# Attention times v with two matmuls per block instead of three: the high part of v against both parts of the probabilities side by side

## The chip, the cores and the metric

One core of one Trainium2 chip runs the whole program. The metric is the device time of one execution in microseconds (us), lower is better. TensorE does the matmuls, VectorE, ScalarE and GpSimd the elementwise work, and SyncE issues the DMAs.

## The reference

One transformer layer with layer norm ahead of each part. x has 2048 rows of 256; there are 16 heads of 128 columns and causal masking; the second part is a sum of 8 products, which is a product with the sum of 8 factors.

```python
x = x + attn(layernorm(x), W_K, W_Q, W_V, W_O)
x = x + (einsum('btd,rde->bte', layernorm(x), factors) / sqrt(rank) + bias)
# attn, per head i:
k, q, v = W_K[i] @ x, W_Q[i] @ x, W_V[i] @ x
scores = q @ k.T                       # masked above the diagonal
z = softmax(scores / sqrt(256)) @ v
out = W_O @ z                          # summed over heads
```

## The kernel before

Every F32 operand of a large product is split in two F16 parts, a high part (the rounded value) and a low part (what is left), and a product is three matmuls into one F32 sum: high by high, high by low, low by high. The sequence is cut into 16 tiles of 128 rows. A *slot* k is one tile of one head, so 256 slots; the order of the tiles within a head is the list ORDER (9, 6, 8, 7, 15, 0, 14, 1, 13, 2, 12, 3, 10, 5, 11, 4), large and small by turns. All engines run through the slots in the same order, each with its own instruction queue, and meet at semaphores.

In slot k TensorE makes the scores of slot k (`scores`, L626 to L628), then the *pieces* of the next head that the slot has (`piece`: 512 columns of k, q or v, L503 and L514, into the single bank m_ps; or the small "max" and "spread" products that find the scale of the weights of a head), then the product with v of slot k - 6 in two halves (`values`, L574 to L576), and between the halves the product with W_O of slot k - 7 (`output`, L639 to L641). `values` has one block per 128 keys up to the diagonal: tile t has t + 1. A piece waits until VectorE and ScalarE have taken the piece before it out of the bank. Pieces lie at fixed places in a head, IN_SLOT: k at 0, 3, 6, 8, q at 1, 5, 7, 9, "max" at 4, "spread" at 10, v at 11, 13, 14, 15. They are made one head ahead ("max" and "spread" two heads), so the last heads lack them.

ScalarE makes the high part of a piece, the exponentials (`exponentials`, L768) and the high part of the probabilities, p_hi; GpSimd makes p_lo. SyncE turns both with DMA transposes into pt_hi and pt_lo, several slots ahead of their use.

VectorE in slot k: the row maximum of the scores with the mask added on the diagonal block (`row_max`, L944 to L960), in place 2 also the largest weight of a head (`head_amax`, L806), the low part of the slot's piece (`piece_lo`: L846, or top and top_diag, L828 and L830, for "max"), the sum into the accumulator of slot k - 7 (`accumulate`, L969), then `z_parts` (L980 to L986): it takes z of slot k - 6 out of PSUM in two F16 parts. z and the output of one slot share a PSUM bank, and two banks take turns (`z_bank`, `o_bank`).

Of the kernel before, what the change touches and what calls it, by code (L numbers as in the profile page):

```python
# [7 lines left out]
ALU = mybir.AluOpType  # L8
ACT = mybir.ActivationFunctionType
AX = mybir.AxisListType  # L10
F32 = mybir.dt.float32
F16 = mybir.dt.float16
# [4 lines left out]
P = 128  # L17
# [11 lines left out]
def preln_attention_ffn(nc, x, weights, factors, bias, out):  # L29
    S, D = x.shape[1], x.shape[2]  # L30
    H, Dh = weights.shape[0], weights.shape[1]
    R = factors.shape[0]
    QT = S // P
# [57 lines left out]
    P_PAIRS, T_PAIRS = 2, 4  # L91
# [4 lines left out]
    def z_down(t):  # L96
        return 2.0 ** -(15 + int(np.ceil(np.log2((t + 1) * P))))

    def tile_of(k):
        return ORDER[k % QT]  # L100

    def head_of(k):
        return k // QT

    def par(k):
        return k % 2

    def hpar(k):
        return head_of(k) % 2

    def exists(k):
        return 0 <= k < TILES

    def columns(k):

        a = (tile_of(k - 1) + 1) * P if k % 2 else 0
        return slice(a, a + (tile_of(k) + 1) * P)

    def p_place(k):
        return (k // 2) % P_PAIRS  # L120

    def t_place(k):
        return (k // 2) % T_PAIRS

    def last_of_pair_before(k, pairs):

        return (k // 2 - pairs) * 2 + 1 if k % 2 == 0 else -1

    def tiles(k):
        return k + 1  # L130
# [7 lines left out]
    def transposed(k):  # L138

        return 16 * (k // T_SLOTS + 1)  # L140

    def split_by_act(n):

        return sum(p[0] in "kqv" for p in PIECES[:n])

    def after(what, h, c):
        return PIECES.index((what, h, c)) + 1
# [19 lines left out]
    def run_slots(slot):  # L167
        for k in range(TILES + LAG_OUT):
            slot(k)
# [14 lines left out]
    with ExitStack() as ctx:  # L184
        def sb(name, shape, dt):
            return ctx.enter_context(nc.sbuf_tensor(name, shape, dt))
# [4 lines left out]
        def sem(name):  # L191
            return ctx.enter_context(nc.semaphore(name))
# [12 lines left out]
        v_hi = sb("v_hi", [P, 2, QT, P], F16)  # L205
        v_lo = sb("v_lo", [P, 2, QT, P], F16)
        prob = sb("prob", [P, P_PAIRS, PAIR], F32)
        p_hi = sb("p_hi", [P, P_PAIRS, PAIR], F16)
        p_lo = sb("p_lo", [P, P_PAIRS, PAIR], F16)
        pt_hi = sb("pt_hi", [P, T_PAIRS, QT + 1, P], F16)  # L210
        pt_lo = sb("pt_lo", [P, T_PAIRS, QT + 1, P], F16)
        z_hi = sb("z_hi", [P, 2, P], F16)
        z_lo = sb("z_lo", [P, 2, P], F16)
        ident32 = sb("ident32", [P, P], F32)
        mask32 = sb("mask32", [P, P], F32)
        spread32 = sb("spread32", [P, P], F32)
# [38 lines left out]
        zo_ps = [z_ps[:, :], o_ps[:, :]]  # L255
        x_ps = [zo_ps, [s_ps[:, 3, :], s_ps[:, 4, :]], zo_ps, zo_ps]

        def z_bank(k):

            return zo_ps[par(k)][:, 0:P]  # L260

        def o_bank(k):
            return zo_ps[par(k)][:, P:P + D]

        def w_part(buffer, h, j):
            return buffer[:, h % W_BUFS, j, :].rearrange("p (k h) -> p k h", k=KD)
# [63 lines left out]
        pt_lo_ready = [sem(f"pt_lo_ready{i}") for i in range(T_SLOTS)]  # L330
        pv_done = sem("pv_done")
        z_hi_ready = sem("z_hi_ready")
        z_lo_ready = sem("z_lo_ready")
        out_full = sem("out_full")
        acc_added = sem("acc_added")
# [26 lines left out]
        @block.sync  # L362
        def _(sp):
            def load_weights(h):
                if h > 0:
                    sp.wait_ge(w_scaled, h)
                sp.dma_start(w_raw[:, :, :], weights[h:h + 1].rearrange("i p j d -> p (i j) d")).then_inc(w_loaded, 16)

            for c in range(NC):
                if c == 1:  # L370
                    load_weights(0)
                sp.dma_start(acc[:, c * TPC:(c + 1) * TPC, :], x_dram[:, c * TPC:(c + 1) * TPC, :]).then_inc(x_loaded[c], 16)
            load_weights(1)
            sp.dma_start(f_raw[:, :, :, :].rearrange("p r k e -> p (r k) e"),
                         f_dram.rearrange("p r k e -> p (r k) e")).then_inc(f_loaded, 16)
            sp.dma_start(bias_row[:, :], bias.rearrange("(a d) -> a d", a=1).broadcast_to([P, D])).then_inc(f_loaded, 16)
            sp.wait_ge(consts_ready, CONSTS)

            def slot(k):
                kh = k - LAG_HI  # L380
                if exists(kh):
                    b0, n, old = columns(kh).start // P, tile_of(kh) + 1, last_of_pair_before(kh, T_PAIRS)
                    sp.wait_ge(p_hi_ready, tiles(kh))
                    if exists(old):
                        sp.wait_ge(pv_done, tiles(old))
                    sp.dma_start_transpose(pt_hi[:, t_place(kh), b0:b0 + n, :],
                                           p_hi[:, p_place(kh), columns(kh)]).then_inc(pt_hi_ready[kh % T_SLOTS], 16)
                    sp.wait_ge(p_lo_ready, tiles(kh))
                    sp.dma_start_transpose(pt_lo[:, t_place(kh), b0:b0 + n, :],
                                           p_lo[:, p_place(kh), columns(kh)]).then_inc(pt_lo_ready[kh % T_SLOTS], 16)  # L390
                if k in LOAD_AT:
                    load_weights(LOAD_AT[k])

            run_slots(slot)
            for i, t in enumerate(ORDER):
                sp.wait_ge(res_ready, i + 1)
                sp.dma_start(out_dram[:, t, :], res[:, t, :]).then_inc(stored, 16)
            sp.wait_ge(stored, 16 * QT)
# [77 lines left out]
        def _(pe):  # L476
            mm = nc.tensor.matmul
# [82 lines left out]
            def values(k, part):  # L560
                if not exists(k):
                    return
                hp, pt, n = hpar(k), t_place(k), tile_of(k) + 1
                b0 = columns(k).start // P
                if part == 0:
                    pe.wait_ge(pt_hi_ready[k % T_SLOTS], transposed(k))
                    pe.wait_ge(pt_lo_ready[k % T_SLOTS], transposed(k))
                    if k % QT == 0:
                        pe.wait_ge(piece_hi_done, split_by_act(after("v", head_of(k), NC - 1)))
                        pe.wait_ge(piece_lo_done, after("v", head_of(k), NC - 1))  # L570
                    if exists(k - 2):
                        pe.wait_ge(acc_added, tiles(k - 2))
                for b in (range(0, n // 2), range(n // 2, n))[part]:
                    mm(z_bank(k), v_hi[:, hp, b, :], pt_hi[:, pt, b0 + b, :], start=(b == 0), stop=False)  # L574
                    mm(z_bank(k), v_hi[:, hp, b, :], pt_lo[:, pt, b0 + b, :], start=False, stop=False)  # L575
                    last = mm(z_bank(k), v_lo[:, hp, b, :], pt_hi[:, pt, b0 + b, :], start=False, stop=(b == n - 1))  # L576
                if part == 1:
                    last.then_inc(pv_done, 1)

# [53 lines left out]
            def output(ko):  # L633
                if not exists(ko):
                    return
                pe.wait_ge(z_hi_ready, tiles(ko))
                pe.wait_ge(z_lo_ready, tiles(ko))
                zp, h = par(ko), head_of(ko)
                mm(o_bank(ko), z_hi[:, zp, :], wo_part(w_hi, h), start=True, stop=False)  # L639
                mm(o_bank(ko), z_hi[:, zp, :], wo_part(w_lo, h), start=False, stop=False)  # L640
                mm(o_bank(ko), z_lo[:, zp, :], wo_part(w_hi, h), start=False, stop=True).then_inc(out_full, 1)  # L641
# [150 lines left out]
        def _(dve):  # L792
            v = nc.vector
# [182 lines left out]
            def z_parts(kh, kv):  # L976
                zp = par(kv)
                if exists(kv):
                    dve.wait_ge(pv_done, tiles(kv))
                    v.tensor_scalar(z_hi[:, zp, :], z_bank(kv), z_down(tile_of(kv)), None, ALU.mult).then_inc(z_hi_ready, 1)  # L980
                if exists(kh):
                    dve.wait_ge(exp_done, tiles(kh))
                    v.reciprocal(row_rec[:, par(kh):par(kh) + 1], row_sum[:, par(kh):par(kh) + 1]).then_inc(rec_done, 1)
                if exists(kv):
                    dve.wait_ge(z_hi_ready, tiles(kv))
                    v.scalar_tensor_tensor(z_lo[:, zp, :], z_bank(kv), z_down(tile_of(kv)), z_hi[:, zp, :],  # L986
                                           ALU.mult, ALU.subtract).then_inc(z_lo_ready, 1)

            def normaliser(kh):
                if exists(kh):  # L990
# [54 lines left out]
```

## Time and profile before

| | before |
|---|---|
| median of 3 runs | 1126.09 us (1125.44 to 1127.45) |
| the profiled execution | 1125.72 us, of it the span of the trace 1123.8 us |
| TensorE busy | 1095.1 us, 97% |
| VectorE busy | 937.5 us, 83% |
| ScalarE busy | 761.9 us, 68% |
| GpSimd busy | 640.2 us, 57% |
| matmuls | 11742, each with a weight load |
| DMA | 159.40 MB, mean 142 GB/s |

The span runs from the first to the last instruction of the program in the trace; the profiled execution's time is 1.9 us longer. Busy shares are averages over the span. Matmuls overlap, so their printed durations (219 ns for 128 columns) are longer than the step from one to the next.

### The profile page before, as it was taken

To read this page: it belongs to the slowest core of one execution; us is meant where nothing else is said; L and a number is where in the kernel's file an instruction comes from. 1 tells how busy PE (TensorE), PEld (TensorE's weight loads), DVE (VectorE), ACT (ScalarE), POOL (GpSimd) and SP (SyncE) were. 2 spreads that over 40 slices of the span, in tenths; PEclk is the share of its full clock that TensorE was granted. 3 is DMA by queue.
4 is the path that set the end of the run, shared out by engine and by line. 5 is a ranking of instruction groups with operands and counts; after the bars stand their busy time and mean duration, and the time that the engine had idled before them with its cause. 6 is when DMAs were issued, how large, how long until landed. Compare 5 with 4: busy or idle time off the path is not lost.

```text
span 1123.8 us, 30257 instructions
## 1 busy us (share of the span) xinstructions
PE 1095.1 (97%) x11742; PEld 812.3 (72%) x11742; DVE 937.5 (83%) x2939; ACT 761.9 (68%) x1107; POOL 640.2 (57%) x377
## 2 busy tenths in 40 slices
PE   6799999999999999999999999999999999999998
PEld 4466677776877777786777768777686777768777
DVE  6687888888888888888888888888888888888896
ACT  5866576676767667676776767667676766766762
POOL 2345765465565655655555556456564655645674
PEclk9999999999999999999999999999999999999999
DMA  5387679788798979778898877979798896887885
GB/s 192 65 155 127 122 132 156 141 148 143 150 141 135 157 133 156 138 137 157 126 163 128 164 128 141 159 134 154 133 157 142 127 171 123 137 143 137 148 152 122
DMA packets 582508, 159.40 MB, mean 142 GB/s; under 512 B 574048, under 2 KB 580320, under 8 KB 582368
## 3 DMA queue, kind: packets, MB, share of 16 engines
q1 hardware_dynamic: 582368, 157.49, 80.0%
q8 instruction: 94, 1.54, 0.5%
q14 instruction: 46, 0.38, 0.1%
HBM read 12.71 MB, written 2.10 MB: 13 GB/s over the span
## 4 chain that ended last, share of the span: by engine, by line
PE 93%; DVE 4%; issue 1%; ACT 1%; DMA 1%; SPq 0%; DVEq 0%; ACTq 0%
PE m_ps L503 14%; PE s_ps L626 10%; PE s_ps L628 10%; PE s_ps L627 10%; PE z_ps L574 8%; PE z_ps L575 8%; PE z_ps L576 8%; PE m_ps L514 7%; PE o_ps L576 3%; PE o_ps L574 3%; PE o_ps L575 3%; PE o_ps L639 1%; PE o_ps L641 1%; PE o_ps L640 1%; PE z_ps L639 1%; PE z_ps L641 1%
## 5 line engine op out<-in xcount | busy, mean ns | idle before, releaser
L467 POOL TENSOR_TENSOR p_lo<-prob,p_hi 128x1280 f16<-128x1280 f32 (+15 forms) x256 | 573.1, 2253 | 439.6 <-ACT p_hi L757 439.6
L768 ACT ACTIVATE prob<-s_ps,exp_bias,c_score 128x1280 f32<-128x1280 f32 (+15 forms) x256 | 322.7, 1260 | 91.4 <-DVE exp_bias L960 91.3
L576 PE MATMUL z_ps<-pt_hi,v_lo 128*128 128x128 f16 x1600 | 281.2, 219 | 0.0
L575 PE MATMUL z_ps<-pt_lo,v_hi 128*128 128x128 f16 x1600 | 281.2, 219 | 0.0
L574 PE MATMUL z_ps<-pt_hi,v_hi 128*128 128x128 f16 x1600 | 281.1, 219 | 0.0
L757 ACT CAST p_hi<-prob 128x1280 f16<-128x1280 f32 (+15 forms) x256 | 279.7, 1092 | 1.6
L944 DVE TENSOR_REDUCE max_left<-s_ps 128x1 f32<-128x1024 f32 (+7 forms) x240 | 232.9, 970 | 33.5 <-PE s_ps L628 30.7
L626 PE MATMUL s_ps<-k_hi,q_hi 128*128 128x512 f16 (+3 forms) x640 | 222.3, 347 | 2.7 <-issue 2.7
L627 PE MATMUL s_ps<-k_lo,q_hi 128*128 128x512 f16 (+3 forms) x640 | 222.3, 347 | 0.0
L628 PE MATMUL s_ps<-k_hi,q_lo 128*128 128x512 f16 (+3 forms) x640 | 219.8, 347 | 0.0
L574 PEld LDWEIGHTS z_ps<-pt_hi,v_hi 128*128 128x128 f16 x1600 | 157.5, 98 | 9.2 <-issue 0.2
L575 PEld LDWEIGHTS z_ps<-pt_lo,v_hi 128*128 128x128 f16 x1600 | 156.3, 98 | 8.2
L576 PEld LDWEIGHTS z_ps<-pt_hi,v_lo 128*128 128x128 f16 x1600 | 156.3, 98 | 0.0
L574 PE MATMUL o_ps<-pt_hi,v_hi 128*128 128x128 f16 x576 | 108.9, 219 | 0.2 <-DVE acc L969 0.2
L576 PE MATMUL o_ps<-pt_hi,v_lo 128*128 128x128 f16 x576 | 108.9, 219 | 0.0
L575 PE MATMUL o_ps<-pt_lo,v_hi 128*128 128x128 f16 x576 | 108.9, 219 | 0.0
L950 DVE CUSTOM_DVE_ANT_0 s_ps<-s_ps,mask,max_left 128x128 f32<-128x128 f32 x240 | 86.1, 359 | 22.9 <-DVE max_left L944 0.5
L677 ACT ACTIVATE k_hi<-m_ps 128x512 f16<-128x512 f32 x61 | 36.4, 597 | 100.4 <-PE m_ps L503 100.4
L628 PEld LDWEIGHTS s_ps<-k_hi,q_lo 128*128 128x128 f16 x640 | 62.5, 98 | 57.8
L626 PEld LDWEIGHTS s_ps<-k_hi,q_hi 128*128 128x128 f16 x640 | 62.5, 98 | 49.9 <-issue 3.3
L627 PEld LDWEIGHTS s_ps<-k_lo,q_hi 128*128 128x128 f16 x640 | 62.5, 98 | 45.3
L677 ACT ACTIVATE q_hi<-m_ps 128x512 f16<-128x512 f32 x60 | 35.8, 597 | 68.0 <-PE m_ps L503 68.0
(162 smaller groups left out, 2168.7 us busy)
## 6 DMA issues: line engine op xcount, KB each, us to landing
w_raw<-in_weights SPq DMA_DIRECT2D x16, 512.0 KB, 4.4
pt_hi<-p_hi SPq DMA_TRANSPOSE x256, 3.8
pt_lo<-p_lo SPq DMA_TRANSPOSE x256, 3.7
acc<-in_L_attn_x SPq DMA_DIRECT2D x4, 512.0 KB, 7.0
f_raw<-in_L_ffn_factors SPq DMA_DIRECT2D x1, 2048.0 KB, 9.0
out_x<-f_raw SPq DMA_DIRECT2D x16, 128.0 KB, 1.8
bias_row<-in_L_ffn_bias SPq DMA_DIRECT2D x1, 128.0 KB, 8.9
```

The source lines that it names most:

```text
L467: nc.gpsimd.tensor_tensor(out=p_lo[:, p_place(k), columns(k)], in0=prob[:, p_place(k), columns(k)], in1=p_hi[:, p_place(k), columns(k)], o ...
L503: last = mm(to, w_part(wt, h, "qk".index(what))[:, kd, :], xt[:, kd, c * BANK:(c + 1) * BANK], start=(n == 0), stop=(n == 3 * KD - 1))
L574: mm(z_bank(k), v_hi[:, hp, b, :], pt_hi[:, pt, b0 + b, :], start=(b == 0), stop=False)
L575: mm(z_bank(k), v_hi[:, hp, b, :], pt_lo[:, pt, b0 + b, :], start=False, stop=False)
L576: last = mm(z_bank(k), v_lo[:, hp, b, :], pt_hi[:, pt, b0 + b, :], start=False, stop=(b == n - 1))
L626: mm(s_ps[:, b0 + b, 0:w], q_hi[:, hp, tq], k_hi[:, hp, ks], start=True, stop=False)
L627: mm(s_ps[:, b0 + b, 0:w], q_hi[:, hp, tq], k_lo[:, hp, ks], start=False, stop=False)
L628: last = mm(s_ps[:, b0 + b, 0:w], q_lo[:, hp, tq], k_hi[:, hp, ks], start=False, stop=True)
L757: nc.scalar.copy(p_hi[:, p_place(k), columns(k)], prob[:, p_place(k), columns(k)]).then_inc(p_hi_ready, 1)
L768: nc.scalar.activation(prob[:, p_place(k), columns(k)], s_ps[:, :, :].rearrange("p b n -> p (b n)")[:, b0 * BANK:b0 * BANK + w], ACT.Exp, ...
L944: v.tensor_reduce(max_left[:, one], s_flat[:, 0:left], AX.X, ALU.max).then_inc(max_done, 1)
L950: v.tensor_tensor_reduce(out=s_flat[:, w - P:w], in0=s_flat[:, w - P:w], in1=mask32[:, :], scale=1.0, scalar=max_left[:, one] if left > 0 ...
```

## The change

pt_hi and pt_lo become one tile pt, in which the high and the low part of a block lie side by side, so the transposes write every other block of 128. A block of `values` becomes two matmuls: v_hi by both parts at once, 256 columns, into two column ranges of the bank (high by high in the first, high by low in the second), and v_lo by the high part, 128 columns, which adds to the second range. z in the bank is now 256 columns wide instead of 128, and the output has the columns behind it. `z_parts` has one more VectorE operation: z_hi from the first range, z_rest (F32) as what z_hi leaves of it, and z_lo as z_rest plus the second range, with a wait between the last two. The mask stays where it was.

```diff
-        pt_hi = sb("pt_hi", [P, T_PAIRS, QT + 1, P], F16)
-        pt_lo = sb("pt_lo", [P, T_PAIRS, QT + 1, P], F16)
+        pt = sb("pt", [P, T_PAIRS, QT + 1, 2, P], F16)
+        z_rest = sb("z_rest", [P, 2, P], F32)
...
-            return zo_ps[par(k)][:, 0:P]
+            return zo_ps[par(k)][:, 0:2 * P]
...
-            return zo_ps[par(k)][:, P:P + D]
+            return zo_ps[par(k)][:, 2 * P:2 * P + D]
...
-                    sp.dma_start_transpose(pt_hi[:, t_place(kh), b0:b0 + n, :],
+                    sp.dma_start_transpose(pt[:, t_place(kh), b0:b0 + n, 0, :],
...
-                    sp.dma_start_transpose(pt_lo[:, t_place(kh), b0:b0 + n, :],
+                    sp.dma_start_transpose(pt[:, t_place(kh), b0:b0 + n, 1, :],
...
-                    mm(z_bank(k), v_hi[:, hp, b, :], pt_hi[:, pt, b0 + b, :], start=(b == 0), stop=False)
-                    mm(z_bank(k), v_hi[:, hp, b, :], pt_lo[:, pt, b0 + b, :], start=False, stop=False)
-                    last = mm(z_bank(k), v_lo[:, hp, b, :], pt_hi[:, pt, b0 + b, :], start=False, stop=(b == n - 1))
+                    mm(z_bank(k), v_hi[:, hp, b, :], pt[:, tp, b0 + b, :, :].rearrange("p s q -> p (s q)"),
+                       start=(b == 0), stop=False)
+                    last = mm(z_bank(k)[:, P:2 * P], v_lo[:, hp, b, :], pt[:, tp, b0 + b, 0, :], start=False, stop=(b == n - 1))
...
-                    v.tensor_scalar(z_hi[:, zp, :], z_bank(kv), z_down(tile_of(kv)), None, ALU.mult).then_inc(z_hi_ready, 1)
+                    v.tensor_scalar(z_hi[:, zp, :], z_bank(kv)[:, 0:P], z_down(tile_of(kv)), None, ALU.mult).then_inc(z_hi_ready, 1)
...
-                    v.scalar_tensor_tensor(z_lo[:, zp, :], z_bank(kv), z_down(tile_of(kv)), z_hi[:, zp, :],
-                                           ALU.mult, ALU.subtract).then_inc(z_lo_ready, 1)
+                    v.scalar_tensor_tensor(z_rest[:, zp, :], z_bank(kv)[:, 0:P], z_down(tile_of(kv)), z_hi[:, zp, :],
+                                           ALU.mult, ALU.subtract).then_inc(z_rest_ready, 1)
+                    dve.wait_ge(z_rest_ready, tiles(kv))
+                    v.scalar_tensor_tensor(z_lo[:, zp, :], z_bank(kv)[:, P:2 * P], z_down(tile_of(kv)), z_rest[:, zp, :],
+                                           ALU.mult, ALU.add).then_inc(z_lo_ready, 1)
```

TensorE at place 5 of a middle head, before: the last score matmul, the piece q of six matmuls, the first half of `values` (two blocks) and the first output matmuls.

```order
L628 MATMUL s_ps<-k_hi,q_lo 128x128
L503 MATMUL m_ps<-xt_hi,w_hi 128x512 x2
L503 MATMUL m_ps<-xt_lo,w_hi 128x512 x2
L503 MATMUL m_ps<-xt_hi,w_lo 128x512 x2
L574 MATMUL o_ps<-pt_hi,v_hi 128x128
L575 MATMUL o_ps<-pt_lo,v_hi 128x128
L576 MATMUL o_ps<-pt_hi,v_lo 128x128
L574 MATMUL o_ps<-pt_hi,v_hi 128x128
L575 MATMUL o_ps<-pt_lo,v_hi 128x128
L576 MATMUL o_ps<-pt_hi,v_lo 128x128
L639 MATMUL z_ps<-w_hi,z_hi 128x256
```

The same place in the changed kernel, where lines are one higher:

```order
L629 MATMUL s_ps<-k_hi,q_lo 128x128
L504 MATMUL m_ps<-xt_hi,w_hi 128x512 x2
L504 MATMUL m_ps<-xt_lo,w_hi 128x512 x2
L504 MATMUL m_ps<-xt_hi,w_lo 128x512 x2
L575 MATMUL o_ps<-pt,v_hi 128x256
L577 MATMUL o_ps<-pt,v_lo 128x128
L575 MATMUL o_ps<-pt,v_hi 128x256
L577 MATMUL o_ps<-pt,v_lo 128x128
L640 MATMUL z_ps<-w_hi,z_hi 128x256
```

Each block has one row less; what stands ahead of and behind the blocks is as it was. VectorE at place 4 of a middle head, before, from the end of the piece "max" to the end of the slot (out_scale is the factor for a later accumulation):

```order
L830 TENSOR_SCALAR top_diag<-ident,top 128x4
L969 SCALAR_TENSOR_TENSOR acc<-o_ps,out_scale,acc 128x256
L980 TENSOR_SCALAR z_hi<-z_ps 128x128
L983 RECIPROCAL row_rec<-row_sum 128x1
L986 SCALAR_TENSOR_TENSOR z_lo<-z_ps,z_hi 128x128
L992 TENSOR_SCALAR out_scale<-row_rec,c_out 128x1
```

And in the changed kernel:

```order
L831 TENSOR_SCALAR top_diag<-ident,top 128x4
L970 SCALAR_TENSOR_TENSOR acc<-o_ps,out_scale,acc 128x256
L981 TENSOR_SCALAR z_hi<-z_ps 128x128
L984 RECIPROCAL row_rec<-row_sum 128x1
L987 SCALAR_TENSOR_TENSOR z_rest<-z_ps,z_hi 128x128
L990 SCALAR_TENSOR_TENSOR z_lo<-z_ps,z_rest 128x128
L996 TENSOR_SCALAR out_scale<-row_rec,c_out 128x1
```

z_rest stands where z_lo stood, and z_lo has moved one row down, with out_scale and the next slot behind it.

## Rows read from the trace of the kernel before

**Rows 1.** The page: TensorE's busy time, and the chain's shares by engine.
```profile
PE 1095.1 (97%) x11742; PEld 812.3 (72%) x11742; DVE 937.5 (83%) x2939; ACT 761.9 (68%) x1107; POOL 640.2 (57%) x377
...
PE 93%; DVE 4%; issue 1%; ACT 1%; DMA 1%; SPq 0%; DVEq 0%; ACTq 0%
```

**Rows 2.** Timeline, TensorE, half a product: start, duration, instruction, [idle before].
```profile
617.50 0.22 PE L574 MATMUL z_ps<-pt_hi,v_hi 128*128 128x128 f16 x1
...
618.84 0.38 PE L626 MATMUL s_ps<-k_hi,q_hi 128*128 128x512 f16 x1
```

**Rows 3.** Timeline, TensorE, place 5 of head 8, then of head 14.
```profile
593.20 0.22 PE L628 MATMUL s_ps<-k_hi,q_lo 128*128 128x128 f16 x1
593.38 0.59 PE L503 MATMUL m_ps<-xt_hi,w_hi 128*128 128x512 f16 x2
...
594.67 0.22 PE L574 MATMUL o_ps<-pt_hi,v_hi 128*128 128x128 f16 x1
...
990.46 0.22 PE L628 MATMUL s_ps<-k_hi,q_lo 128*128 128x128 f16 x1
990.52 0.59 PE L503 MATMUL m_ps<-xt_hi,w_hi 128*128 128x512 f16 x2
```

**Rows 4.** Timeline, VectorE, places 1 to 4 of head 8.
```profile
580.32 0.69 DVE L846 SCALAR_TENSOR_TENSOR q_lo<-m_ps,q_hi 128x512 f16<-128x512 f32 x1 [0.26 <-ACT q_hi L677]
...
581.64 0.29 DVE L986 SCALAR_TENSOR_TENSOR z_lo<-o_ps,z_hi 128x128 f16<-128x128 f32 x1
581.85 0.20 DVE L992 TENSOR_SCALAR out_scale<-row_rec,c_out 128x1 f32<-128x1 f32 x1
...
585.98 0.20 DVE L992 TENSOR_SCALAR out_scale<-row_rec,c_out 128x1 f32<-128x1 f32 x1
586.10 1.08 DVE L944 TENSOR_REDUCE max_left<-s_ps 128x1 f32<-128x896 f32 x1
...
589.31 0.20 DVE L992 TENSOR_SCALAR out_scale<-row_rec,c_out 128x1 f32<-128x1 f32 x1
589.54 1.22 DVE L944 TENSOR_REDUCE max_left<-s_ps 128x1 f32<-128x1024 f32 x1
...
593.00 0.23 DVE L830 TENSOR_SCALAR top_diag<-ident,top 128x4 f32<-128x4 f32 x1
```

**Rows 5.** The chain in order of time: pieces at places 5, 6, next 5.
```profile
593.41 1.42 PE m_ps L503 x6
598.43 1.29 PE m_ps L503 x6
...
659.64 1.43 PE m_ps L503 x6
```

**Rows 6.** Groups of VectorE: busy us, mean ns of one, idle before.
```profile
L969 DVE SCALAR_TENSOR_TENSOR acc<-z_ps,out_scale,acc 128x256 f32<-128x256 f32 x128 | 60.8, 475 | 0.9 <-PE z_ps L641 0.8
...
L986 DVE SCALAR_TENSOR_TENSOR z_lo<-z_ps,z_hi 128x128 f16<-128x128 f32 x128 | 37.3, 291 | 0.1
...
L957 DVE TENSOR_SCALAR max_all<-max_right,max_diag 128x1 f32<-128x1 f32 x112 | 24.0, 214 | 4.0
```

**Rows 7.** Waits, whole run: us in total, times, longest.
```profile
DVE q_lo L846 <- ACT q_hi L677: 35.8, 61, 1.7
DVE max_left L944 <- PE s_ps L628: 30.7, 70, 1.3
DVE v_lo L846 <- ACT v_hi L677: 28.9, 47, 1.2
DVE z_hi L980 <- PE z_ps L576: 24.8, 56, 0.9
```

**Rows 8.** Waits from 1034 us to the end.
```profile
DVE max_left L944 <- PE s_ps L628: 2.4, 5, 0.8
...
PE o_ps L639 <- DVE z_lo L986: 0.4, 1, 0.4
```

**Rows 9.** The page: DMA queue, packets, MB, share of 16 engines.
```profile
q1 hardware_dynamic: 582368, 157.49, 80.0%
```

More of the change, by code:

```diff
@@ L332, in preln_attention_ffn @@
         z_hi_ready = sem("z_hi_ready")
+        z_rest_ready = sem("z_rest_ready")
         z_lo_ready = sem("z_lo_ready")
@@ L562, in values @@
                     return
-                hp, pt, n = hpar(k), t_place(k), tile_of(k) + 1
+                hp, tp, n = hpar(k), t_place(k), tile_of(k) + 1
                 b0 = columns(k).start // P
```

## Prediction

> **What bounds the kernel now.** First the busy times and the chain that ended last: TensorE is busy 97% of the span and holds 93% of the chain [rows 1]. The first thing to see is that TensorE is nearly always the one that others wait for. The second view is TensorE's own timeline, to get the pitch of a matmul, since the printed durations overlap: in one half of a product with v, 24 matmuls of 128 columns start between 617.50 and 618.84, so one costs 1.34/24 = 55.8 ns [rows 2]. The six matmuls of 512 columns in the piece at 593.38 end in the next start at 594.67, 215 ns each [rows 3]. Between these, cost per column is (215 - 55.8)/384 = 0.415 ns, and a matmul of 256 columns should take 55.8 + 128 x 0.415 = 109 ns.
>
> Then the places where TensorE does stand still. Within one head of 16 slots I call slot k's position k mod 16 its place. At place 5 the three short score matmuls are followed by the piece q, whose bank the piece "max" of place 4 used before; it waits for VectorE's top_diag. In head 8 the piece starts 0.18 us behind the last score matmul (593.20, 593.38), where back to back it would be 0.06, as in head 14, which has no "max" (990.46, 990.52) [rows 3]. So 0.12 us per head is already a wait for VectorE: top_diag ends at 593.00 + 0.23 = 593.23, and the start follows 0.15 later [rows 3, 4]. The chain shows the same: the piece of place 5 takes 1.42 to 1.43 us there, the other k and q pieces 1.29, and it comes back every 66.23 us in twelve heads (2 to 13) [rows 5]; head 1 has its own, longer wait for top_diag. I read this as the weak point: TensorE is the bound, but once per head its clock is set by VectorE, with no slack left.
>
> Third view, VectorE's timeline behind that top_diag. VectorE last waits in earnest at place 1, for q_hi (0.26 us, 580.32). From there to top_diag at 593.00 it runs through the rest of place 1, places 2 (with the head's amax) and 3, and the row maximum of place 4, without a printed wait [rows 4]. One wait is hidden in starts: at place 4 max_left starts 0.23 us behind out_scale (589.31, 589.54), where at place 3 the same pair takes 0.12 (585.98, 586.10). So that stretch has about 0.11 us to give, no more.
>
> **The change, part by part.** *TensorE.* Per block of keys three matmuls (3 x 55.8 = 167.4 ns) become one of 256 and one of 128 columns (109 + 55.8 = 164.8): 2.6 ns less. The columns are the same, 384; only one start per block goes. There are 16 x (1 + ... + 16) = 2176 blocks, so TensorE saves 5.7 us in all, 0.5%; that is the whole possible gain. Nothing between 0 and this was measured for 256 columns reading two halves of one tile; the nearest rows are those two sizes.
>
> *VectorE.* z_hi stays, the old z_lo becomes z_rest, and a third operation over 128 columns of PSUM is added in each of 256 slots. It has to wait for z_rest, which stands right ahead of it. A z_lo takes 291 ns; a VectorE operation that waits for the one right ahead stands idle 4.0 us/112 = 36 ns first [rows 6]. So each slot gets 0.327 us longer, and z_lo is that much later. The bounds: at least 0.21 us, the step from z_lo to what follows it now (581.64, 581.85) [rows 4], if the wait cost nothing; at most 0.51, if F32 in and out cost as much as accumulate's 475 ns for 256 columns, the nearest row with both [rows 6], plus the 36 ns. I take 0.327, since z_lo has the shape and its F16 partner is the only difference. The Trainium skill's page "VectorE: DVE Perf Modes" (section on the TRN2 errata) counts 120 cycles plus one per element at 0.96 GHz for PSUM to SBUF, an estimate of 258 ns; by that the sum below would be some 4 us smaller. The rows have 291 for this shape, and they decide.
>
> *What it meets.* In a whole run VectorE waits 35.8 + 30.7 + 28.9 + 24.8 = 120 us for TensorE and ScalarE [rows 7], and 256 x 0.327 = 84 us is asked for. On the average it fits; at place 4 it does not. Between q_lo at place 1 and top_diag at place 4 lie the z parts of places 1, 2 and 3: 3 x 0.327 = 0.98 us. 0.11 of it vanishes in the hidden wait, 0.87 arrives at top_diag, and the piece at place 5, which has no slack, starts 0.87 later. Queued behind that piece on TensorE is all the rest: the product of place 5, the output matmuls, the next scores. After it VectorE finds waits again (q_lo at place 5 and so on) and catches up. In return TensorE gets from one such piece to the q piece of the next head's place 1 with 103 of the 136 blocks of a head (slots of places 1 to 4 multiply the other 33, in VectorE's shadow): 103 x 2.6 ns = 0.27 us saved. Per head: 0.87 - 0.27 = +0.60 us, and twelve periods lie between the wait of head 1 and that of head 13: **+7.2 us**.
>
> *The ends.* Up to head 1's wait the savings (0.3 us) and one to two uncovered operations stand against each other: +0.3 (0 to 0.6). From head 13's wait to the last head there is no "max" piece and TensorE is the bound: 239 blocks, -0.6 us. In the last head and the tail (slots 240 to 262) there are no pieces and VectorE is close to the bound: 22 added operations are 7.2 us. Its largest wait there is 2.4 us for TensorE's scores, and TensorE itself waits for z_lo [rows 8]. With its smaller waits and the overlapped starts I estimate 6.4 us; were all of that free cover, 0.8 us would be left, and were none, 7.2. Some of the score matmuls that it waits for are themselves behind exponentials whose bias VectorE makes, so about half: **+3.5**.
>
> *DMA and the rest.* The transposes have the same number, size and queue order; only the step between destination blocks doubles. I cost this at nothing, with the queue at 80.0% of the 16 engines [rows 9]. z and output share a bank as before.
>
> Sum: 0.3 + 7.2 - 0.6 + 3.5 = +10.4 us on the profiled execution's 1125.7, which is 1136.1; the median of the runs is 0.4 above the profiled one. I say **1136 us**, 0.9% slower. With 0.21 per operation the per-head term is 0.63 - 0.11 - 0.27 = 0.25, 3.0 us over twelve, and with the small end of the others (0, -0.6, 0.8) the sum is +3.2: 1129. With 0.51 it is 1.53 - 0.38 = 1.15, 13.8 us, and with 0.6, -0.6 and 5.5 the sum is +19: 1145.
>
> **The rivals.** *The added operation is hidden* (the other side): VectorE's 120 us of waits cover 84, TensorE's 5.7 us come through, 1120 us. It would need 0.98 us of slack between places 1 and 4; the rows show 0.11, and it decides only if the stretch gives up some 0.7 us more. Against it speaks the 0.12 that TensorE waits there today. Chance 0.08.
> *The two cancel*: the operation costs about 0.2 us, the tail absorbs nearly all of it, and the result lies within 0.2% (2.3 us, about what a measurement can tell from none) of 1126. Chance 0.10.
> *VectorE becomes the bound throughout*: each wait it has now moves along with it, because q_hi and the scores are themselves late; 15 heads x 16 x 0.327 = +78 us, 1204. For it: exponentials of large tiles follow exp_bias directly. Against it: the four groups [rows 7] end on work that TensorE paces, directly or through ScalarE. Chance 0.03.
> *The transposes slow down* with the doubled step in the destination: from packets a quarter longer on, 80.0% becomes 100% [rows 9], and each further tenth adds some 90 us: 1216 at 35%. The packets of one block land in the same pattern as now, so I give it 0.04. The Trainium skill, "DMA: Bandwidth & Descriptors" (Latency and other measured facts), has 261 GB/s for transposes with a non-contiguous middle dimension against 350 to 400 for contiguous ones, which is this direction.
> *My forecast*, the wait at place 5 and the tail, has 0.75.
>
> Slower is 0.75 + 0.03 + 0.04 = 0.82, no change 0.10, faster 0.08. The range 1128 to 1143 takes in the low bound and nearly the high one, and leaves out rivals at 1120, 1204 and 1216, about 0.15 in all, and a little of the forecast's own end.
>
> **What would show it.** TensorE: 2176 matmuls fewer, 109 ns from a 256-column one to the next. Place 5: the piece starts 1.1 us behind the score matmuls (0.06 + 0.12 + 0.87 + 33 x 2.6 ns), and the chain repeats every 66.8 us, not 66.23. VectorE: 256 x 0.291 = 75 us busier, shorter waits for q_hi and v_hi. The tail: longer waits of the output matmuls for z_lo. DMA share about 79%. I am wrong if that piece starts as promptly as now, or if waits for VectorE show at other places as well.

## The result: 1.0% slower

The changed kernel takes 1138.06 us (median of 4 runs, 1136.28 to 1139.65), the kernel before 1126.62 us in 4 runs beside it (1125.44 to 1127.45). The ratio is 1.0105, with a 95% interval of 1.009 to 1.012. The profiled execution took 1137.91 us, 1136.0 of it the span. Runs of one kernel differ by some 1.5 us with the mean granted clock of TensorE: of 29 later runs of the kernel before, 14 took 1125.56 to 1126.27 us at 0.997 to 0.998 of full speed, and 15 took 1127.24 to 1127.52 us, all but one at 0.995.

First the page of the changed kernel: busy times, the chain that ended last by engine and then by line, and the DMA queue (packets, MB, share of 16 engines).

```profile
PE 1094.3 (96%) x9566; PEld 784.0 (69%) x9566; DVE 1003.4 (88%) x3195; ACT 767.1 (68%) x1107; POOL 640.3 (56%) x377
...
q1 hardware_dynamic: 582368, 157.49, 76.9%
...
PE 73%; DVE 20%; issue 3%; ACT 2%; POOL 1%; DMA 0%; DVEq 0%; ACTq 0%; POOLq 0%
```

TensorE is as busy as before with 2176 matmuls fewer, in a span that is 12 us longer. What has changed is the chain [rows 1]: VectorE holds 20% of it instead of 4%. Nothing became much slower; at some places the kernel now runs at VectorE's pace.

The waits of the whole run say where (us in total, times, longest). VectorE's four rows answer to [rows 7]; the two of TensorE are new among the longer ones:

```profile
DVE q_lo L847 <- ACT q_hi L678: 21.5, 61, 1.7
DVE v_lo L847 <- ACT v_hi L678: 16.6, 43, 1.2
...
PE m_ps L504 <- DVE top_diag L831: 11.6, 13, 1.2
...
DVE z_hi L981 <- PE z_ps L577: 10.1, 42, 0.8
DVE max_left L945 <- PE s_ps L629: 9.0, 19, 2.7
...
PE z_ps L640 <- DVE z_lo L990: 2.1, 4, 1.4
```

VectorE's four waits have fallen from 120 to 57 us, so most of the added operation did go into waits, as the averages allowed. Against that stand two waits of TensorE for VectorE: 11.6 us for top_diag in 13 heads (1.2 of it, in head 1, was there before), and 2.1 us for z_lo, in the last head (0.6 before).

TensorE's timeline at place 5 of head 8 (start, duration, instruction, and idle before), to be read beside [rows 3]:

```profile
598.62 0.22 PE L629 MATMUL s_ps<-k_hi,q_lo 128*128 128x128 f16 x1
599.70 0.59 PE L504 MATMUL m_ps<-xt_hi,w_hi 128*128 128x512 f16 x2 [0.86 <-DVE top_diag L831]
```

and VectorE's timeline ahead of it, beside [rows 4]: the parts of z at place 3, then the row maximum and top_diag of place 4.

```profile
595.22 0.29 DVE L987 SCALAR_TENSOR_TENSOR z_rest<-o_ps,z_hi 128x128 f32<-128x128 f32 x1
595.55 0.29 DVE L990 SCALAR_TENSOR_TENSOR z_lo<-o_ps,z_rest 128x128 f16<-128x128 f32 x1
595.75 0.20 DVE L996 TENSOR_SCALAR out_scale<-row_rec,c_out 128x1 f32<-128x1 f32 x1
595.88 1.21 DVE L945 TENSOR_REDUCE max_left<-s_ps 128x1 f32<-128x1024 f32 x1
...
599.33 0.23 DVE L831 TENSOR_SCALAR top_diag<-ident,top 128x4 f32<-128x4 f32 x1
```

The step from z_rest to z_lo is 0.33 us, which is what each slot got longer. max_left now follows out_scale after 0.13, where it was 0.23: the small hidden slack is used up. The piece starts 1.08 us behind the score matmul, before 0.18. In the chain, beside [rows 5], this piece comes back after 66.79 us:

```profile
599.70 1.46 PE m_ps L504 x6
604.74 1.29 PE m_ps L504 x6
...
656.52 1.21 DVE amax L807
666.49 1.46 PE m_ps L504 x6
```

amax of place 2, 10 us ahead of the piece, is now a link of the chain: from the end of place 1 to place 5 the end of the kernel hangs on VectorE. Before, no link of VectorE stood there.

### The profile page after: what moved, and what is told of

It is laid out like the page before. It is cut to its first block, busy times and chain, and to the rows that moved or that the text cites. A ratio compares the mean times of both kernels' runs of the same rounds, so it can differ in the third digit from the quotient of the medians.

```text
span 1136.0 us, 26161 instructions
## 1 busy us (share of the span) xinstructions
PE 1094.3 (96%) x9566; PEld 784.0 (69%) x9566; DVE 1003.4 (88%) x3195; ACT 767.1 (68%) x1107; POOL 640.3 (56%) x377
## 3 DMA queue, kind: packets, MB, share of 16 engines
q1 hardware_dynamic: 582368, 157.49, 76.9%
## 4 chain that ended last, share of the span: by engine, by line
PE 73%; DVE 20%; issue 3%; ACT 2%; POOL 1%; DMA 0%; DVEq 0%; ACTq 0%; POOLq 0%
PE m_ps L504 13%; PE z_ps L575 12%; PE s_ps L627 8%; PE s_ps L629 8%; PE s_ps L628 8%; PE m_ps L515 7%; PE z_ps L577 6%; DVE max_left L945 5%; PE o_ps L575 4%; DVE acc L970 2%; PE o_ps L577 2%; DVE s_ps L951 2%; DVE amax L807 1%; DVE max_right L956 1%; DVE z_lo L990 1%
## 5 line engine op out<-in xcount | busy, mean ns | idle before, releaser
L575 PE MATMUL z_ps<-pt,v_hi 128*128 128x256 f16 x1600 | 291.4, 273 | 0.3 <-DVE acc L970 0.3
L577 PE MATMUL z_ps<-pt,v_lo 128*128 128x128 f16 x1600 | 277.7, 219 | 0.0
L575 PEld LDWEIGHTS z_ps<-pt,v_hi 128*128 128x128 f16 x1600 | 157.7, 99 | 24.7 <-issue 0.5
L577 PEld LDWEIGHTS z_ps<-pt,v_lo 128*128 128x128 f16 x1600 | 156.5, 98 | 8.2
L575 PE MATMUL o_ps<-pt,v_hi 128*128 128x256 f16 x576 | 120.8, 273 | 1.3 <-DVE acc L970 1.3
L577 PE MATMUL o_ps<-pt,v_lo 128*128 128x128 f16 x576 | 108.0, 219 | 0.0
L504 PE MATMUL m_ps<-xt_hi,w_hi 128*128 128x512 f16 x242 | 71.9, 379 | 15.6 <-DVE top_diag L831 11.6
L956 DVE TENSOR_REDUCE max_right<-s_ps 128x1 f32<-128x128 f32 (+6 forms) x112 | 76.9, 686 | 0.0
L678 ACT ACTIVATE v_hi<-m_ps 128x512 f16<-128x512 f32 x62 | 36.8, 594 | 57.6 <-PE m_ps L515 57.5
```

Source lines behind the costliest of these rows:

```text
L504: last = mm(to, w_part(wt, h, "qk".index(what))[:, kd, :], xt[:, kd, c * BANK:(c + 1) * BANK], start=(n == 0), stop=(n == 3 * KD - 1))
L575: mm(z_bank(k), v_hi[:, hp, b, :], pt[:, tp, b0 + b, :, :].rearrange("p s q -> p (s q)"), start=(b == 0), stop=False)
L577: last = mm(z_bank(k)[:, P:2 * P], v_lo[:, hp, b, :], pt[:, tp, b0 + b, 0, :], start=False, stop=(b == n - 1))
L678: nc.scalar.mul(dst, bank(i), QKV_DOWN).then_inc(piece_hi_done, 1)
```

## The experiments

All ratios are against the kernel before, run beside each on the same chip, with 95% intervals. Its medians there were 1127.32 us (runs 1 to 4), 1127.41 (5 to 8) and 1127.24 (9 to 12), so microseconds of different groups compare to some tenths only, and a ratio can differ from the quotient of two medians by 0.0005. "Period" is the distance of two heads' pieces behind top_diag (heads 8 and 9), "wait" TensorE's sum for top_diag at those pieces in all heads.

| kernel | median us (runs) | ratio | period us | wait us |
|---|---|---|---|---|
| before | 1126.62 (4) | | 66.23 | 1.2 |
| changed | 1138.06 (4) | 1.0105 [1.009, 1.012] | 66.79 | 11.6 |
| 1 third operation left out | 1122.09 (4) | 0.9958 [0.9942, 0.9974] | 65.92 | 1.2 |
| 2 before, with the operation | 1141.89 (4) | 1.0133 [1.0116, 1.0150] | 67.05 | 10.6 |
| 3 left out at places 1 to 3 | 1126.38 (10) | 0.9997 [0.9987, 1.0006] | 65.92 | 1.4 |
| 4 left out at the other places | 1137.30 (4) | 1.0088 [1.0070, 1.0106] | 66.80 | 11.7 |
| 5 left out from slot 240 on | 1132.84 (4) | 1.0050 [1.0037, 1.0064] | 66.78 | 11.6 |
| 6 changed, "max" moved | 1138.56 (4) | 1.0098 [1.0084, 1.0111] | 66.86 | 8.2 |
| 7 before, "max" moved | 1134.34 (5) | 1.0058 [1.0045, 1.0071] | 66.81 | 7.7 |
| 8 as 6, old product at the end | 1134.62 (5) | 1.0062 [1.0048, 1.0076] | 66.86 | 8.1 |
| 9 old product where it is tight | 1124.37 (11) | 0.9979 [0.9971, 0.9988] | 65.97 | 1.3 |
| 10 as 6, top_diag in columns | 1130.25 (5) | 1.0033 [1.0020, 1.0046] | 66.21 | 0.3 |
| 11 as 7, top_diag in columns | 1125.05 (11) | 0.9981 [0.9972, 0.9989] | 66.11 | 0.3 |
| 12 as 8, top_diag in columns | 1126.94 (12) | 1.0002 [0.9993, 1.0010] | 66.22 | 0.3 |

**1 and 2: the two halves of the change apart.** The theory is that of the prediction: two matmuls for three save some 5 us, and the third VectorE operation costs about 15. The rival is that the wide matmuls or the new layout of the transposes cost the time. In run 1:

```diff
-                    v.scalar_tensor_tensor(z_rest[:, zp, :], z_bank(kv)[:, 0:P], z_down(tile_of(kv)), z_hi[:, zp, :],
-                                           ALU.mult, ALU.subtract).then_inc(z_rest_ready, 1)
-                    dve.wait_ge(z_rest_ready, tiles(kv))
-                    v.scalar_tensor_tensor(z_lo[:, zp, :], z_bank(kv)[:, P:2 * P], ...
+                    v.scalar_tensor_tensor(z_lo[:, zp, :], z_bank(kv)[:, 0:P], z_down(tile_of(kv)), z_hi[:, zp, :],
+                                           ALU.mult, ALU.subtract).then_inc(z_lo_ready, 1)
```

> The changed kernel without its third VectorE operation: z_lo is z of the first column range minus z_hi, as before, and the second range (high by low products) is left out of the result. TensorE does all matmuls of the change. Theory (the third operation on VectorE is the whole loss, two matmuls per block are worth about 2.5 ns a block): the wait at place 5 falls back to 0.12 + 0.09 us, the head's period to 66.23 - 0.27 = 65.96 us, and the time to 1121 to 1124 us, below before. Rival (the wide matmul or the strided destination of the transposes costs something itself): at or above before, 1126 us or more, and the step behind a 256-column matmul over 112 ns or a larger DMA share.

Run 2 does the reverse with the kernel before: z_lo goes to z_rest, and a dependent operation of the same shape makes z_lo from it.

> The kernel before, three matmuls and all, with one more VectorE operation of the same shape in z_parts that waits for the one ahead of it (z_rest in F32, then z_lo = 0 x z + z_rest). Theory: the wait at place 5 as in the changed kernel, period 66.23 + 0.87 = 67.1 us, tail +3.7, no savings: 1139 to 1143 us, some 4 us above the changed kernel. Rival (VectorE has enough waits to cover it): 1126 us.

Measured: 1122.09 us, 0.42% faster than before, and 1141.89 us, 1.33% slower. The two matmuls alone bring a saving; the operation alone costs 1.33% of 1127, 15 us, and brings the wait for top_diag with it (10.6 us in 13 heads). The halves add up: -0.42 and +1.33 make +0.91, where the change has +1.05 [0.9, 1.2]. The rival falls.

**3 and 4: where the operation costs.** Of 256 of these operations, run 3 leaves out the 39 at places 1, 2 and 3 of heads 1 to 13, run 4 the 169 at the other places of these heads (z's second range is left out of z_lo there).

```diff
+            def skip_third(k):
+                return 1 <= k // QT <= 13 and k % QT in (1, 2, 3)       # run 4: not in (1, 2, 3)
...
+                    if skip_third(kv + LAG_PV):
+                        v.scalar_tensor_tensor(z_lo[:, zp, :], z_bank(kv)[:, 0:P], ...
+                        return
```

> The changed kernel with the third operation left out at places 1, 2 and 3 of heads 1 to 13 alone (39 of 256 slots; there the second range is left out of z). Theory (only these three places lie ahead of top_diag): the wait at place 5 falls to about 0.2 us, the period from 66.8 to about 65.9 us, 12 periods give 10 to 12 us: 1126 to 1128 us. Rival (each added operation costs alike, VectorE being the bound): 39 of 256 of the loss, 2 to 3 us: 1135 to 1136 us.

> The counterpart: the third operation stays at places 1, 2 and 3 of heads 1 to 13 and is left out at the other 13 places of these heads (169 of 256 slots). Theory: period still 66.8 us, 1136 to 1139 us, as the changed kernel. Rival (each added operation costs alike): two thirds of the loss gone, 1128 to 1131 us.

This is the test of the whole argument, and it is clear: without the 39 operations the time falls by 11.7 us, as much as the change had cost (ratio 0.9997, no difference from before), and taking away 169 others changes nothing that can be measured (1.0088 against 1.0105, the intervals overlap). The chain of run 3, in which the period is 659.47 - 593.55 = 65.92, and then its wait for top_diag:

```profile
593.55 1.45 PE m_ps L504 x6
...
659.47 1.45 PE m_ps L504 x6
```
```profile
PE m_ps L504 <- DVE top_diag L831: 1.4, 2, 1.2
```

and the wait of run 4, unchanged from the full change:

```profile
PE m_ps L504 <- DVE top_diag L831: 11.7, 13, 1.2
```

**5: the tail.** The operation is left out from slot 240 on, with the same edit and k >= (H - 1) * QT.

> The changed kernel without the third operation in slots 240 and later (the last head and the tail; 22 of 256, there the second range is left out of z). Theory (the tail is VectorE's and pays 3.5 to 3.7 us for it): 1134 to 1135 us, the heads before unchanged at a period of 66.8 us. Rival (the tail is hidden, and all the loss is at place 5): 1137 to 1139 us, as the changed kernel.

1132.84 us, 5.2 below the changed kernel and below the 1134 to 1135 expected. With the 11.7 of run 3 this makes 16.9, where leaving out all 256 operations brought 16.0 (run 1), so these two places are the whole cost. Part of that is saving: with the shorter product and no third operation the stretch is below before's. In the profiles, from the end of the exp_bias of slot 240 to the end, it is 84.9 us before, 88.3 changed, 84.1 here. TensorE's wait for z_lo is back to its earlier 0.6 us:

```profile
PE z_ps L640 <- DVE z_lo L991: 0.6, 1, 0.6
```

**6 to 8: a repair that failed.** If VectorE is late at place 5 because it has too much to do in places 2 to 4, moving work away should help. The edit does "max" at place 2 and amax at place 0, from head 2 on:

```diff
+    IN_SLOT_MOVED = {2 if p == 4 else p: what for p, what in IN_SLOT.items()}
...
-        return {2: 9}.get(h, (h - 2) * QT + 2)
+        return {2: 9, 3: 18}.get(h, (h - 2) * QT)
```

Run 6 does it to the changed kernel, run 7 to the kernel before, run 8 to the changed kernel with three matmuls and two operations from slot 240 on.

> The changed kernel, complete, with the work ahead of top_diag moved: from head 2 on the piece max at place 2 instead of 4, and amax at place 0 instead of 2. Theory: no piece waits behind a late top_diag any more, TensorE paces the head, period 66.23 - 0.12 - 0.34 = 65.8 us, 12 periods give 12 us: 1125 to 1127 us. Rival (the added operations would only make the next place wait, VectorE being full): 1132 us or more.

> The kernel before with the same move. Theory: it loses only its 0.12 us of wait per head, 12 x 0.12 = 1.5 us: 1124.5 to 1126 us. Rival (the move is worth 12 us by itself): 1115 us.

> The changed kernel with that move, complete, and with three matmuls per block and one operation less for the z parts that VectorE takes from slot 240 on. Theory: both losses gone, the savings of some 2000 blocks left: 1121.5 to 1124 us, below the kernel before. Rival (the tail was hidden): as the one with the move alone.

All three miss: 1138.56, 1134.34, 1134.62. Run 8 confirms the tail once more (3.9 below run 6), but the move brings nothing to the changed kernel, and costs 7 us in the kernel before. Run 7's own timeline shows why: GpSimd's operations around the "max" of a head (two back to back in one row), and VectorE's top_diag.

```profile
520.05 4.47 POOL L469 TENSOR_TENSOR p_lo<-prob,p_hi 128x1280 f16<-128x1280 f32 x2 [4.00 <-ACT p_hi L759]
...
522.70 1.85 DVE L832 TENSOR_SCALAR top_diag<-ident,top 128x4 f32<-128x4 f32 x1
```

top_diag, four columns, lasts 1.85 us in the place of 0.23, and ends at 524.55, 0.03 us after GpSimd's operation (520.05 + 4.47 = 524.52). So it is in each of 12 heads (1.83 to 1.85), and in run 6 too (1.24 to 1.26, again to the end of GpSimd's). At its old place in the kernel before, in heads 2 to 13, top_diag starts when GpSimd has 0.16 to 0.19 us to go, and shows 0.23 [rows 4]; only in head 1 does it meet a p_lo in the middle, and there it lasts 1.42 us, again to 0.03 us behind GpSimd's end. That is the longer wait of head 1, which the prediction had left unexplained. The theory that came out of the miss: a VectorE operation of this form, from SBUF to SBUF, can't run beside GpSimd's. Others can: exp_bias, one column, never lasted over 0.22 us, and w_scale, a reciprocal over four columns of F32 from SBUF to SBUF, lasted 164 to 169 ns in all 16 heads of the kernel before, 13 times wholly inside an operation of GpSimd. So four columns alone are not the condition. The Trainium skill, "SBUF — State Buffer" (SBUF: two separate sides), says that VectorE, in a mode that uses two ports, and GpSimd share a pair of SBUF ports as an exclusive lock, which the first to start holds for its whole instruction while the other blocks. By that rule top_diag, if it runs in such a mode, would not end before GpSimd's operation, and the trace agrees: it ends 0.03 us behind it.

**9 to 12: the repair again, and another.** Runs 10, 11 and 12 are 6, 7 and 8 with top_diag written a column at a time:

```diff
-                    v.tensor_scalar(top_diag[:, :], ident32[:, 0:4], top[:, 0:1], 1e-30,
-                                    ALU.mult, ALU.max).then_inc(piece_lo_done, 1)
+                    for j in range(4):
+                        last = v.tensor_scalar(top_diag[:, j:j + 1], ident32[:, j:j + 1], top[:, 0:1], 1e-30,
+                                               ALU.mult, ALU.max)
+                    last.then_inc(piece_lo_done, 1)
```

> The changed kernel, complete, with the maximum's piece at place 2 and amax at place 0 as in the run that moved them, and with the operation that writes top_diag (4 columns) written as four operations of one column each. Theory A (the move lost its gain because that one operation, which now starts beside a transfer of probabilities by GpSimd, lasted until GpSimd's operation ended, 1.25 us in the place of 0.23; an operation of one column, as exp_bias, never lasted over 0.22 us there): top_diag takes four times 0.15 to 0.2 us, ends 0.6 us after it starts, TensorE's wait for it falls from 8.2 us to under 2, the period from 66.85 to 65.9 to 66.2, the time from 1138.6 to 1126 to 1130. Rival B (amax at place 0 makes the parts of the product late, or the shape of the move itself costs the time): the time stays at 1136 or more.

> The kernel before with the same move and the four operations of one column. Theory A (GpSimd's operation held top_diag for 1.85 us): the 0.6 us per head that the move cost goes away: from 1134.3 to 1123 to 1127, period 65.9 to 66.2, top_diag's wait under 2 us. Rival B (the move itself costs): 1132 or more.

> The changed kernel with the move, the four one-column operations, and three matmuls and two operations on the product's parts in the last head and behind it. Theory A: 1134.6 less 12 periods of 0.75 to 0.95 us, 1122 to 1126, so 0.1 to 0.5 per cent faster than before. Rival B (the move itself costs): 1132 or more.

Run 9 leaves the order alone and takes the old product (three matmuls, two operations) where the rows say it is tight. It leaves nothing out of the result, so it also tests whether run 3 was fast only because it did less work.

```diff
+    def three(k):
+        return k + LAG_PV >= (H - 1) * QT or (k + LAG_PV) % QT in (1, 2, 3)
...
+                    if three(k):
+                        for w, half in ((v_hi, 0), (v_hi, 1), (v_lo, 0)):
+                            last = mm(z_bank(k)[:, 0:P], w[:, hp, b, :], pt[:, tp, b0 + b, half, :], ...
+                        continue
```

> The changed kernel, complete, with three matmuls per block and two operations on the product's parts where these parts fall in places 1 to 3 of a head or in the last head and behind it; elsewhere two matmuls and three operations. Theory (the third operation costs time at these slots alone, and the shorter product gives nothing back elsewhere but the 0.2 to 0.3 us per head that the period showed when those slots left it out): the product's savings and costs add up to 1121 to 1125 us, 0.3 to 0.5 per cent faster than before, with a period of 65.9 us in the chain and no wait for top_diag over 0.3 us. Rival (the run that left the operation out at places 1 to 3 was as fast as before because it left a range of work out, not because of where): three full matmuls in those slots put the time back to 1129 us or more.

The four columns settle it. The rows of top_diag by tile (times, minimum, median and longest in ns, first and last start), first of run 7, then of run 11:

```profile
L832 DVE TENSOR_SCALAR top_diag<-ident,top x16: 229/1836/1849, 8.9 to 923.6; 128x4 f32<-128x4 f32 x16
```
```profile
L833 DVE TENSOR_SCALAR top_diag<-ident,top x64: 203/205/215, 8.9 to 915.6; 128x1 f32<-128x1 f32 x64
```

No one-column operation is held, though 52 of the 64 lie wholly inside an operation of GpSimd. Run 11 is 9.3 us faster than run 7, run 10 8.3 faster than run 6, and run 12 7.7 faster than run 8; the waits for top_diag at the pieces fall to 0.3 us in all three. Run 10 came out 0.25 us above the window expected, and run 12 1 us: their period is 66.2, not the 65.92 of run 1. What holds most of the last 0.3 us per head stands in run 10's timeline at place 7 of head 8, first VectorE, then TensorE:

```profile
601.27 0.68 DVE L851 SCALAR_TENSOR_TENSOR k_lo<-m_ps,k_hi 128x512 f16<-128x512 f32 x1
```
```profile
601.66 0.27 PE L630 MATMUL s_ps<-k_lo,q_hi 128*128 128x256 f16 x1
601.77 0.27 PE L631 MATMUL s_ps<-k_hi,q_lo 128*128 128x256 f16 x1
602.10 0.59 PE L506 MATMUL m_ps<-xt_hi,w_hi 128*128 128x512 f16 x2
```

The score matmuls follow each other by 0.11 us, and the piece starts 0.22 later than that, 0.15 us behind the end of VectorE's k_lo of place 6, as it did behind top_diag. With three operations in each slot VectorE is now late at a later piece of the head: the move shifted part of the wait. Run 11, with two, does not wait there, and its period is 66.11.

Run 9 has the lowest median of those that leave nothing out, 1124.37 us, 0.2% faster than before [0.9971, 0.9988], where 0.3 to 0.5% had been expected; so run 3's gain came from where the operation was left out, not from less work. Its chain (period 659.91 - 593.94 = 65.97) and its waits are like those of run 3, with z_lo's as in run 5:

```profile
593.94 1.45 PE m_ps L507 x6
...
659.91 1.45 PE m_ps L507 x6
```
```profile
PE m_ps L507 <- DVE top_diag L839: 1.3, 2, 1.2
...
PE z_ps L648 <- DVE z_lo L996: 0.6, 1, 0.6
```

Run 11, which keeps the old product, moves "max" and writes top_diag in columns, gains the same (0.9981): it removes the 0.12 us per head for which TensorE waited in the kernel before, and 0.9 us of head 1's wait. Run 9 and run 11 are not told apart by their intervals.

## Why the prediction was right, and where it was off

Forecast 1136.0 us, +10.4 on the profiled execution; measured 1138.06, and +12.2 between the two profiled executions. Term by term, in the times of these two:

- **Matmuls.** 109 ns for 256 columns, 164.8 per block forecast. In the row from 597.51 on, six blocks take 0.99 us up to the next scores, 165 ns each. Run 1, in which this is all there is, saves 0.42%, 4.7 us; 5.7 was the forecast of the whole saving. The prediction took 128 and 512 columns for the nearest rows; a nearer one was there, the output matmuls of the kernel before, 256 columns and 0.11 us from one to the next:

```profile
595.00 0.27 PE L639 MATMUL z_ps<-w_hi,z_hi 128*128 128x256 f16 x1
595.11 0.27 PE L640 MATMUL z_ps<-w_lo,z_hi 128*128 128x256 f16 x1
```

The changed kernel's row:

```profile
597.51 0.27 PE L575 MATMUL z_ps<-pt,v_hi 128*128 128x256 f16 x1
597.62 0.22 PE L577 MATMUL z_ps<-pt,v_lo 128*128 128x128 f16 x1
597.68 0.27 PE L575 MATMUL z_ps<-pt,v_hi 128*128 128x256 f16 x1
...
598.50 0.22 PE L627 MATMUL s_ps<-k_hi,q_hi 128*128 128x128 f16 x1
```

- **The operation.** 0.327 forecast, 0.33 measured from start to start, of it 291 ns busy, as the row of z_rest and z_lo has it (busy us, mean ns, idle before: 4.4 us over 128 are 34 ns):

```profile
L987 DVE SCALAR_TENSOR_TENSOR z_rest<-z_ps,z_hi 128x128 f32<-128x128 f32 x128 | 37.3, 291 | 0.1
L990 DVE SCALAR_TENSOR_TENSOR z_lo<-z_ps,z_rest 128x128 f16<-128x128 f32 x128 | 37.3, 291 | 4.4
```

The estimate of 258 ns from the Trainium skill's cycles ("VectorE: DVE Perf Modes", TRN2 errata) does not agree with this row; the measured 291 decides. In the sum's own terms 258 would have taken off some 1.6 us (1.2 over the twelve periods, 0.4 at the tail), not the 4 of the prediction.

- **Place 5.** Forecast: a start 1.1 us behind the scores and a period of 66.8, +0.60 per head, +7.2 in all. Measured 1.08 and 66.79, +0.56, and +6.8 over the twelve, a little less than forecast. Runs 3 and 4 show that the cause is the three operations of places 1 to 3, and no others.
- **After head 13.** -0.6 forecast, -0.6 measured up to the scores of slot 240.
- **The tail.** +3.5 forecast, +3.7 measured from there to the last output matmul; run 5 takes it away, and the longer waits for z_lo are the ones forecast. But 3.5 was "about half" of 6.4 us, between bounds of 0.8 and 7.2, and no row gave the half: that it fell so near is luck.
- **The ramp: the term that was mis-sized.** +0.3 forecast, up to head 1's wait; measured +2.34 (the piece at 129.73 before, 132.07 after). Of this, 1.83 us are there by the first scores of slot 3, before any product with v has run. The clock says where. Windows (from : to, length, TensorE busy, granted clock), first of before, then of the changed kernel:

```profile
17.00:37.00 20.00, 13.52 (x75) 1.00 0.27 88
37.00:41.00 4.00, 4.00 (x22) 1.00 0.00 0
```
```profile
17.00:37.00 20.00, 13.39 (x74) 1.00 0.28 92
37.00:41.00 4.00, 4.00 (x13) 0.57 0.00 0
```

In the changed kernel's execution most of the stretch from 37 to 41 us runs at the lower level, 1.2 GHz, behind a stretch of almost the same work. The piece at the head of this stretch starts at 36.53 before and 36.68 changed, the scores of slot 3 at 40.58 and 42.41: 1.7 us are lost in between. The same window of run 11, which keeps the old product, and then of run 10, which has the new one (TensorE is busy 13.13 and 13.10 us in the 20 us ahead of it):

```profile
37.00:41.00 4.00, 4.00 (x12) 0.60 0.00 0
```
```profile
37.00:41.00 4.00, 3.80 (x20) 1.00 0.00 0
```

So the stretch belongs to the execution and not to the change. It leaves 0.6 us for the ramp, where 0.3 (0 to 0.6) was forecast. What sets it off in one execution and not in another stays open. Without the stretch the profiled difference would be some 10.5 us (an estimate, 12.2 less 1.7), next to the 10.4 forecast.

- **VectorE's busy time.** 75 us forecast, 66 measured (937.5 to 1003.4). Where records overlap, the printed sum counts the time once: with fewer waits, more row maxima start behind out_scale at once and share 0.08 us with it (186 in place of 125), which is some 5 of the missing 9 us. The cost per slot was right, the forecast of the printed sum was not.
- **DMA share.** About 79% forecast, 76.9% measured with the same packets. In the fourteen profiles of this study share times span lies between 863 and 909 us, 879 to 909 with the old layout (four) and 863 to 893 with the new (ten), so a few per cent of it are scatter. The rival of slower transposes finds nothing: they land after 3.7 and 3.6 us, before 3.8 and 3.7.

The rivals: that the operation is hidden needed 0.7 us more slack than the rows showed, and the wait of 0.86 us shows that it wasn't there. That the two cancel needed an operation of about 0.2 us and a tail that absorbs it; it took 0.33, and the tail cost 3.7. That VectorE becomes the bound throughout would have made run 4 much faster than the changed kernel; it made no difference.

## What to carry to other kernels

An operation that fits into an engine's waits on the average must still fit between each pair of places where another engine waits for it: here 39 operations of 256, in a stretch with 0.11 us to give, and those from slot 240 on cost all that it cost. Find these stretches in the timeline and keep the cheaper form there alone (run 9), rather than change it everywhere or nowhere. Before moving an operation to a quieter place, look at what the neighbouring engine does at that moment, since the operation may not be the same length there.

## What the runs showed of the hardware that was not expected

- A VectorE tensor_scalar over 4 columns of F32 from SBUF to SBUF stretched to the end of GpSimd's p_lo: 0.23 us alone, 1.25 and 1.85 us beside it, 12 heads of 12 in runs 6 and 7. The record shows no wait; it shows a long operation. Over one column it was never held (203 to 215 ns, 64 of 64 in run 11).
- From 37 to 41 us the granted clock was 0.57 in the profile of the changed kernel and 0.60 in that of run 11, 1.00 in those of the kernel before and of run 10, behind almost the same work; it cost the changed kernel 1.7 us.
